# A graph network kernel: weight stages merged into their neighbours, strips zeroed by two engines, a sum made in PSUM, half a one-hot on ScalarE

## The diff under test

Five things. (1) In the count, ScalarE makes the low one-hot of the second order in two steps, |column - low| and relu(1 - that); VectorE keeps the other three. (2) The weight loads and their small products run inside the ranking's phase, before and after its work. (3) The preparation of the tensor product's weights runs inside the tables' phase; the matmuls that place the ranks follow 22 groups behind instead of 16, through a ring of 7 slots instead of 2. (4) In every segment sum VectorE zeroes only the first half of the strip, and ScalarE the second by copies of zeros; waits for the strip move to where it is used. (5) In the first norm phase TensorE adds x to the spread rows in PSUM by an identity matmul, and statistics and output are read there, with four banks instead of two.

```diff
-LEAD = 16
+LEAD = 22
@@ count_and_rank
+            weights_first(sp)
+            weights_last(sp)
...
+            def count_hots(t, slot):
+                nc.vector.tensor_scalar(one_lo[:, 0, slot, :], k["cols16"][:, 0:P], lo[0][:, ds(t)], None, ALU.is_equal)
+                for c in range(2):
+                    nc.vector.tensor_scalar(one_hi[:, c, slot, :], k["cols16"][:, :], hi[c][:, ds(t)], None,
+                                            ALU.is_equal).then_inc(hot, 1)
...
+            weights_v_last(v, look_ps[0], look_ps[1], same_ps[0])
...
+            def low_apart(t, slot):
+                wait(act, low_hot, t - 1)
+                nc.scalar.activation(apart[:, slot, :], k["cols16"][:, 0:P], ACT.Abs, bias=minus_lo[:, ds(t)]).then_inc(apart_in, 1)
+
+            def low_one(t, slot):
+                wait(act, apart_in, t + 1)
+                wait(act, counted, 2 * (t - 3))
+                nc.scalar.activation(one_lo[:, 1, slot, :], apart[:, slot % 2, :], ACT.Relu, bias=1.0, scale=-1.0).then_inc(low_hot, 1)
...
                         wait(pe, hot, 2 * (4 * i + r) + c + 1)
+                        if c:
+                            wait(pe, low_hot, 4 * i + r + 1)
...
+            weights_pe(pe, look_ps[0], look_ps[1], same_ps[0])
@@ order_tables
+            tp["sp"](sp)
             paced(sp, *parts("sp", sp), ring=BODY)
+            tp["sp_last"](sp)
...
+            def roots(i, g, slot):
+                if isinstance(g, int) and g == 0:
+                    tp["act"](act)
+
+            def turned_down(i, g, slot):
+                if isinstance(g, int) and g == 0:
+                    tp["act_down"](act, before_ps)
+            paced(act, (roots, 3), (turned_down, -LEAD - 2), *parts("act", act), ring=BODY)
...
+                if isinstance(g, int) and g == 2:
+                    pe.wait_ge(spotted, 1)
+                    tp["pe"](pe, before_ps)
...
+            tp["v"](v)
...
+            v.sem_inc(spotted, 1)
+            tp["v_main"](v)
+
+            def pick(i, g, slot):
+                for n in range(2):
+                    wait(v, placed[n], g - SPAN + 1)
...
+            paced(v, (pick, 0), ring=BODY)
+            tp["v_last"](v)
@@ segment_sum (edge_sum likewise, which starts TensorE on "blank" and not on "carried")
+            def blank_out(i, g, slot):
+                if isinstance(g, int) and g == 0:
+                    wait(act, blank, 1)
+                    for n in range(SPAN):
+                        nc.scalar.copy(acc[:, 1, :, n * W:(n + 1) * W], zeros[:, :].unsqueeze(1).to_broadcast([P, kinds, W]))
+                    nc.scalar.copy(acc[:, 1, :, SPAN * W:ACC], zeros[:, 0:P].unsqueeze(1).to_broadcast([P, kinds, P])).then_inc(blanked, 1)
...
+                if isinstance(g, int) and g == SPAN:
+                    wait(v, blanked, 1)
...
-            nc.vector.memset(acc[:, :, :, :], 0.0).then_inc(carried, 1)
+            nc.vector.memset(zeros[:, :], 0.0).then_inc(blank, 1)
+            nc.vector.memset(acc[:, 0, :, :], 0.0).then_inc(carried, 1)
@@ spread_sums
-            wait(pe, used, g - 1)
+            wait(pe, used, g + 1 - spread_banks)
+            to = spread_ps[slot % spread_banks]
+            if plus is not None:
+                x_in, came = plus
+                wait(pe, came[slot], 16 * (i + 1))
+                nc.tensor.matmul(to[:, :], k["ident"][:, :], x_in[:, slot, :], start=True, stop=False)
@@ normalise
-            last = nc.vector.bn_stats(parts[:, slot, j, :], y[:, slot, j * P:(j + 1) * P])
+            last = nc.vector.bn_stats(parts[:, slot, j, :], rows(slot)[:, j * P:(j + 1) * P])
@@ norm_rows
+        in_bank = scale is None and second is None
...
+                if in_bank:
+                    measure(v, spreads, g, slot)
+                    return
```

More of the change, by code:

```diff
@@ L225, in count_and_rank @@
         passed = sem("passed")
+        weights_first, weights_last, weights_pe, weights_v_first, weights_v_last = weights(ph)
+        keyed, apart_in, low_hot = sem("keyed"), sem("apart_in"), sem("low_hot")
         block = ctx.enter_context(nc.Block())
@@ L398, in _, with low_body @@
                 index_step(r, G - 1, G // 2 - 1, 1)
+            weights_v_last(v, look_ps[0], look_ps[1], same_ps[0])
         @block.scalar
         def _(act):
+            act.wait_ge(keyed, 1)
+            def low_apart(t, slot):
[5 more added lines that the diff above has]
+                nc.scalar.activation(one_lo[:, 1, slot, :], apart[:, slot % 2, :], ACT.Relu, bias=1.0, scale=-1.0).then_inc(low_hot, 1)
+            def low_body(i, last=False):
+                for r in range(4):
+                    if not (last and r == 3):
+                        low_apart(4 * i + r + 1, (r + 1) % 2)
+                    low_one(4 * i + r, r)
+            low_apart(0, 0)
+            low_body(0)
+            with act.Fori(1, G - 1) as i:
+                low_body(i)
+            low_body(G - 1, last=True)
             act.wait_ge(hist, 2)
@@ L500, in _ @@
             body(G - 1, last=True)
+            pe.wait_ge(ranked, 2 * T)
+            pe.wait_ge(masked, 2 * T)
+            weights_pe(pe, look_ps[0], look_ps[1], same_ps[0])
 def loads(nc, engine, tile, at, n, top, why):
@@ L507, in loads, with order_tables @@
     return values
-def order_tables(nc, k, d, *besides):
+def order_tables(nc, k, d, product, *besides):
     with nc.cleanup_on_exit(), ExitStack() as ctx:
@@ L525, in order_tables @@
         occupied = [sb("occupied0", [P, T]), sb("occupied1", [P, T])]
-        local = [sb("local0", [P, T]), sb("local1", [P, T])]
-        picks = sb("picks", [P, 2, 2, J, P], F16)
-        row, whole = sb("row", [1, T]), sb("whole", [1, T])
+        local = inner
+        picks = sb("picks", [P, 2, SPAN, J, P], F16)
+        row, whole = sb("row", [1, T]), scan[0:1, :]
         few = sb("few", [1, 16])
@@ L535, in order_tables @@
         sorted_in = sem("sorted_in")
+        spotted = sem("spotted")
         others = [make(ph) for make in besides]
+        tp = product(ph)
         block = ctx.enter_context(nc.Block())
@@ L591, in place @@
                     for j in range(J):
-                        last = nc.tensor.matmul(place_ps[n][:, ds(g * J + j)], picks[:, n, slot % 2, j, :], lane[:, :],
+                        last = nc.tensor.matmul(place_ps[n][:, ds(g * J + j)], picks[:, n, slot % SPAN, j, :], lane[:, :],
                                                 start=True, stop=True, skip_group_check=True)
@@ L605, in step @@
                 v.wait_ge(ready, steps[0])
+            tp["v_clear"](v)
             step(nc.vector.memset(ones_row[:, :], 1.0))
@@ L610, in _ @@
             v.wait_ge(loaded, 32)
+            nc.vector.tensor_copy(k["edge_r"][:, :], fields[0][:, :, 2]).then_inc(sorted_in, 1)
+            nc.vector.tensor_copy(k["vec_r"][:, :, :], fields[0][:, :, 4:7])
             for n, c in enumerate("rs"):
@@ L668, in _ @@
                 step(nc.vector.tensor_scalar(local[n][:, :], scan[:, :], 1.0, None, ALU.subtract))
[L669 to L677, removed]
+            v.sem_inc(spotted, 1)
[3 more added lines that the diff above has]
+                    wait(v, placed[n], g - SPAN + 1)
+                    nc.vector.tensor_tensor(picks[:, n, slot % SPAN, :, :], k["cols16"][:, 0:P].unsqueeze(1).to_broadcast([P, J, P]),
+                                            local[n][:, ds(g * J, J)].unsqueeze(2).to_broadcast([P, J, P]),
+                                            ALU.is_equal).then_inc(picked[n], 1)
+            paced(v, (pick, 0), ring=BODY)
+            tp["v_last"](v)
             for n, c in enumerate("rs"):
@@ L706, in segment_sum @@
         sum_sb = sb("sum_sb", [P, 2, W]) if not plain else None
-        zeros = sb("zeros", [P, W]) if weight is not None else None
+        zeros = sb("zeros", [P, W])
+        blank, blanked = sem("blank"), sem("blanked")
         idx = sb("idx", [P, SPAN, J], I32)
@@ L832, in _ @@
             stages += [(part(act), lead) for part, lead in other["act"]]
-            if stages:
-                paced(act, *stages, ring=BODY)
+            paced(act, *stages, (blank_out, 0), ring=BODY)
         @block.vector
@@ L1108, in v_part @@
                 of = rest
-    return sp_part, v_part
+    return sp_first, sp_last, v_part
 def tensor_product_weights(nc, k, w, ctx):
@@ L1117, in tensor_product_weights, with make @@
     t["mb2"] = ctx.enter_context(nc.sbuf_tensor("tp_mb2", [3, W], BF16))
-    with nc.cleanup_on_exit(), ExitStack() as inner:
-        ph = Phase(nc, inner)
+    def make(ph):
         sb, sem = ph.sb, ph.sem
@@ L1124, in tensor_product_weights, with sp_first @@
         clipped = sb("clipped", [P, T])
[L1125 to L1128, removed]
+        away = sb("away", [P, T, NB])
+        basis = away
+        square = t["dir"]
         length = sb("length", [P, T])
[L1130 to L1136, removed]
```

(120 more changed lines are left out.)

25 lines of the change are left out of this document (13 added, 12 removed).

## The computation

```python
# first stage: messages along edges, summed at the receivers, then the first residual + layer norm
xs, xv = s @ W_up0 / 32**.5, einsum('nmc,mk->nkc', v, W_up1) / 32**.5
w = mlp(radial_embedding(edge_weight)); Y1 = 3**.5 * edge_attr_3 / (norm(edge_attr_3) + 1e-12)
msg = segment_sum(mix(w, xs[src], xv[src], Y1), dst, N)
h = layernorm(x + msg @ W_out)
# later stages: six more of these, each followed by products, norms or residuals
agg = segment_sum(table[src] * weight, dst, N)
```

## Where the time went without the edit

| | |
|---|---|
| median of three runs | 10457.1 us (10441.34 to 10463.47) |
| profiled execution, its own time | 10444.86 us |
| its span in the trace | 10442.8 us |
| mean granted TensorE clock | 0.903 of full speed |
| busy: TensorE, VectorE, ScalarE, GpSimd | 79%, 64%, 49%, 48% |
| memset of the whole strip, edge sum (128x14848) | 12432 ns, once |
| memset of the whole strip, other sums (128x7424) | 6245 ns, six times |
| the same, weighted sum (128x14848) | 12432 ns, once |

### Its profile

How to read it: one execution, slowest core, us unless ns; L and a number is a source line. 1 busy time by engine, 2 the same in 40 slices (tenths; PEclk the granted TensorE clock), 3 DMA queues, 4 the chain that set the end, 5 groups by cost and what they waited for, 6 DMA issues and landing times. The chain is left out here.

```text
span 10442.8 us, 212635 instructions
## 1 busy us (share of the span) xinstructions
PE 8279.5 (79%) x44858; PEld 5848.1 (56%) x44859; DVE 6692.9 (64%) x20512; ACT 5143.5 (49%) x13342; POOL 5023.2 (48%) x5910
## 2 busy tenths in 40 slices
PE   5899957689857868867797887569975699657997
PEld 1344435556546657655586776557445564455545
DVE  7999953266685565567797666557335683456738
ACT  0266634334464474474485576235532365324648
POOL 0277757666467707607666756740027400472003
PEclk9999978889889999999998888779987799778996
DMA  0000016522366696698784367456554576446648
GB/s 6 1 3 3 3 46 196 174 66 81 119 227 192 200 309 191 200 311 246 243 298 144 105 220 245 152 164 225 187 168 151 176 233 204 155 150 199 210 151 295
DMA packets 966463, 1735.24 MB, mean 166 GB/s; under 512 B 178651, under 2 KB 181856, under 8 KB 965852
## 3 DMA queue, kind: packets, MB, share of 16 engines
q1 hardware_dynamic: 828124, 1496.58, 42.8%
q0 software_dynamic: 137984, 234.70, 8.9%
HBM read 982.48 MB, written 748.13 MB: 166 GB/s over the span
## 5 line engine op out<-in xcount | busy, mean ns | idle before, releaser
L773 POOL DMA_INDIRECT rows<-h,idx x1568 | 1551.1, 989 | 503.7 <-issue 466.6
L877 DVE TENSOR_TENSOR acc<-acc,part 128x128 f32 (+1 forms) x2744 | 842.4, 307 | 1373.1 <-issue 590.4
L1926 POOL MEMSET power<- 128x2 f32 (+1 forms) x6 | 0.6, 99 | 2173.4 <-POOLq L2101 1108.0
L1700 PE MATMUL spread<-z,select 128*128 128x128 f32 x4704 | 686.2, 292 | 291.2 <-issue 167.6
L936 PE MATMUL in<-ident,rows 128*128 128x128 f32 x1176 | 266.4, 367 | 738.6 <-DMA rows<-h,idx 738.6
L1700 PEld LDWEIGHTS spread<-z,select 128*128 128x128 f32 x4704 | 606.8, 202 | 364.7 <-issue 224.4
L2149 ACT ACTIVATE wide_sb<-wide,affine 128x512 f32<-128x512 f32 x588 | 455.9, 777 | 571.7 <-PE wide L2179 511.8
L489 PE MATMUL look<-table,lo_t 128*128 128x392 f32 x1568 | 698.9, 527 | 6.7
L1957 DVE BATCH_NORM_STATS2 stats<-y 128x512 f32 (+2 forms) x294 | 204.8, 697 | 714.3 <-PE y L2187 714.3
L265 POOL DMA_INDIRECT sorted_r<-out_rows,idx x392 | 381.2, 973 | 578.1 <-DVE idx L391 426.7
L1725 POOL TENSOR_TENSOR inverse<-spread,minus_half 128x4 f32<-128x4 f32 x392 | 468.4, 1195 | 376.8 <-DVE spread L1738 376.8
(11 more groups left out here) (365 smaller groups left out, 23461.6 us busy)
## 6 DMA issues: line engine op xcount, KB each, us to landing
near<-sum_r SPq DMA_DIRECT2D x686, 256.0 KB
sum_r<-sum_sb SPq DMA_DIRECT2D x392, 256.0 KB
own<-self_q SPq DMA_DIRECT2D x294, 256.0 KB
plus<-groups SPq DMA_DIRECT2D x294, 256.0 KB
sum_r<-acc SPq DMA_DIRECT2D x294, 256.0 KB
groups<-u_t SPq DMA_DIRECT2D x294, 256.0 KB
z_t<-groups SPq DMA_DIRECT2D x294, 256.0 KB
groups<-y_t SPq DMA_DIRECT2D x294, 256.0 KB
```

The source lines that it names most:

```text
L773: nc.gpsimd.indirect_dma_start(rows[:, ring, j, :], None, table, bass.IndirectOffsetOnAxis(ap=idx[:, ring, j:j + 1], axis=0)).then_inc(cam ...
L877: nc.vector.tensor_tensor(to, to, of, ALU.add).then_inc(gathered, 1)
L1700: t = nc.tensor.matmul(spread_ps[par][:, j * P:(j + 1) * P], of[:, par, j, :], by[:, par, j, :], start=True, stop=True)
```

## Measured

New time over old: 0.9902, so faster.

The changed kernel takes 10352.49 us (median of four runs, 10339.64 to 10367.4) against 10449.22 us for the kernel before beside it: a ratio of 0.9902, 95% interval 0.989 to 0.9915. It is faster by 97 us, where 207 us were forecast; 10352 lies above the range's upper end of 10330.

The account below looks back on a forecast made before the run. Five short stages with different limits (VectorE in count and norm phase, GpSimd's gathers in the tables) were summed: 55 + 45 + 35 + 24 + 48 = 207 us off 10457, predicting 10250 us, range 10190 to 10330.

Parts of the forecast that it names:

- the later sums: Six segment sums other than the edge sum: they hide most of their strip gain under the first gathers, 12 us together.
- The weight stages: Weight loads between the ranking's last scatter and the tables' input: laid beside the ranking, they vanish but for one boundary, 45 us.
- The tables: Tensor-product stage merged into the tables' phase: its work delays the pipeline that GpSimd's gathers bound, 35 us net gain.
- The count: VectorE-bound one-hots: one low one-hot moves to ScalarE, whose two operations should fit into 630 ns a column; about 55 us.
- What VectorE gives up with a low one-hot: In the count: a low one-hot costs VectorE about 150 ns.
- The norm phase: First norm phase, VectorE-bound at about 3.3 us a group: the 687 ns add moves to TensorE, 48 of 67 us kept.
- the next limit: In the first norm phase: GpSimd's power at 1.3 us and its copies, and the DMA at 0.7 share, bind after VectorE.
- The strips: Segment sums: edge sum gains 12 us as TensorE and ScalarE wait for a 12.4 us memset; six others 12 together.
- The strongest way to the other side: Count slower by 60 us, norm phase by 100, tables stall by what merged stages save: near 10500 us; slower 0.02.
- The half clock: In the first norm phase: the new matmuls might hold it at half clock, +100 us; part of the slower case.

## Review

### Why the prediction was right in direction and wrong in size

The kernel was forecast to be 207 us faster and became 97 us faster. The direction was right; the size was not, and the time lay outside the range of 10190 to 10330 us. Of the 110 us that are missing, 44 are in the first norm phase, 35 in the count and 15 in the tables' phase; most of the rest is what the later sums were to give.

**What the 97 us are.** The main cause is that two nearly empty stages are gone. The weight loads' stage took 42.3 us and the tensor product's stage 44.1; the tables' phase, which took in the second, grew by 23.8 us. That leaves 63 us of the 96 that the two profiled executions differ by. The count gave 20.4 and the edge sum 15.0. With the count and the norm phase put back as they were, the kernel took 10385.53 us against 10456.73 for the kernel before beside it, a ratio of 0.9938 (0.9917 to 0.9958): 71 us, the greater part of the gain, were still there.

**The weight stages.** 45 us were forecast for the loads and 42.3 measured: right.

**The tables.** The forecast was 35 us net; 20.3 came. That the product's work would delay the tables was foreseen and mis-sized: 10 us were allowed, and it was 24. GpSimd, whose gathers bound the phase, stood still for 15.3 us at once, since TensorE waited 22 us for VectorE's tables and the product's operations behind them; one gather then took 8.37 us in place of 0.95. With those operations moved behind four groups of picks (the one-hots that VectorE makes for placing the ranks), the stall fell to 4.7 us at most, that long gather was gone, and the phase fell from 587.5 to 573.8 us. Which of the two was worth how much, and what the last 10 us are, no run separates.

**The count.** ScalarE was to make one low one-hot a column in two operations, and the step "its two operations per column, with a wait for its own last result, should just fit into the remaining 630 ns" failed. A column took 733 ns. The first operation, which has a bias read from memory, is busy for 402 ns and the second for 293. The Trainium skill (ScalarE: Activation LUTs, What ACT_TABLE_LOAD costs) gives 186 ns plus 0.833 ns an element with immediate operands and 93 ns more for a bias by pointer; the trace agrees, with 293 and 402 ns where an estimate from it makes 293 and 386 for 128 elements. The durations alone would have fitted, since successive operations overlap: with four slots for the first operation's result ScalarE was busy for 186.75 of 200 us with the work of 320 columns, 584 ns each. What did not fit is the wait: with two slots each first operation had to wait until the second, issued just before it, was complete. With four slots the same work ran at 625 ns a column, VectorE was never idle, and the kernel took 10311.26 us. What VectorE gives up with a low one-hot, some 150 ns a column, was nearly right: 787 - 625 = 162 ns.

**The norm phase.** This was the largest miss: 48 us forecast, 4 measured, and none by the direct comparison, 342.2 us with x added in PSUM and 342.5 with x added by VectorE. The limit before was read rightly as VectorE: TensorE waited 102 of 300 us for it. The failed step is the next limit. GpSimd and the DMA were named as what would bind next, and TensorE was said to have room for the addition; its busy share of 73% seems to say so. But TensorE issues in order, and its order has a round trip in it: transposes, ScalarE's copy of them, spreading matmuls. The addition of 1.10 us was put between the copy and the spreading matmuls and so made the round 3.33 us, which happens to be what VectorE had needed. With the same matmul issued one place earlier, while ScalarE copies, the round fell to 2.70 us, the phase to 281.0 us and the kernel to 10298.97 us. Only then did the DMA, which the forecast had named, show as a limit: TensorE waited 21.7 of 200 us for x, at a DMA share of 0.90.

**The strips.** VectorE zeroes only half of each strip now. The edge sum gained 15.0 us where 12 were forecast, since its TensorE and ScalarE no longer wait for a memset of 12.4 us. The other sums are seven, not the six of the forecast; from first to last instruction they took 3740.6 us before and 3734.1 after. These 6 us and not 12 are the smaller miss, and no more than traces of the same code differ by, so nothing is shown to have been gained there.

**The strongest way to the other side** was that ScalarE's waits would make the count slower than before, the stall of the tables would eat what the merged stages save, and the new matmuls would hold the norm phase at half clock. It had two of the places right and the sizes wrong: ScalarE's waits did bind the count, but at 733 ns a column against 787 before, and the tables did stall, by 24 us of the 86 saved. The half clock did not come: the norm phase was granted 0.98, against 0.81 before.

The main cause of the shortfall is three waits that the change itself had put in: TensorE's for ScalarE's copy in the norm phase, lengthened by the addition behind it; ScalarE's for its own result in the count; TensorE's for VectorE, and with it GpSimd's, in the tables' phase. With the three shortened in one kernel it took 10238.4 us, 114 us less than the changed kernel. That this is within 12 us of the forecast is partly luck: the norm phase then gave 67 us where 48 were forecast and the count 61 where 55 were, which makes up for what the later sums didn't give.

### What to carry to other kernels

When work moves to an engine with idle time, draw that engine's chain of one round, with the copies by others that it waits for, before counting its busy share as room; and put the moved instruction where that engine would wait anyway. Size a ring of slots so that no engine waits for what it has just issued. A small stage laid beside a larger one is paid for where it stands in the queue ahead of the engine that bounds the larger one; let it run where that engine's buffers are full.

### What was not expected of the hardware

- A GpSimd gather that takes 0.95 us took 8.37 us: it began in the middle of one of VectorE's picks (operations with two SBUF inputs) and ended 0.83 us after the last of that unbroken run. With the tensor product's work moved behind four groups of picks, eight gathers, each begun together with a pick, took 0.94 or 0.95 us beside a run of 18 picks, 11.29 us long. No run shows what decides between the two.
- The norm phase was granted a mean clock of 0.81 before and 0.98 after (1 is 2.4 GHz, 0.5 is 1.2 GHz): TensorE was busy for 199 us of it before, and for 242 after. The phase was 346 and 342 us long, so it was no shorter for the higher clock while the order of TensorE's work bound it.
- The code behind the norm phase, the same in the changed kernel and its variants, took 7302 to 7340 us (7306 before the change, with other strips); differences of that size between traces mean nothing.
